# A count matrix built from groups of three chunks instead of two, with keys for a tile's own chunks

### Which function is being tuned?

```python
src = jax.random.randint(key2, (200000,), 0, 6250)
dst = (6250 * jax.random.uniform(key3, (200000,)) ** 2.0).astype(int32)
order = jnp.argsort(dst, stable=True); src = src[order]; dst = dst[order]
...
h = relu(layernorm(x)); x = x + L0(h, e16, src, dst)   # two rounds: message sums, GRU
h = relu(layernorm(x)); x = x + L1(h, edges)           # two normalized graph convolutions
h = relu(layernorm(x)); x = x + L2(h, edges, e16)      # mean of the neighbours, last edge's term
h = relu(layernorm(x)); x = x + L3(h, edges, e32)      # a small network on every edge, GRU
# all but the last need, for each node d, a segment sum over its edges:
#   sum of h[src[e]] for dst[e] == d   ==   A @ h,   A[d, s] = number of edges s -> d
```

### What was edited?

A group holds three chunks. Its comparison lays the chunks out one behind another instead of interleaved, and each key stands twice in memory, so that the innermost pair of the comparison is two equal keys. ScalarE writes keys only for blocks of 48 chunks from the tile's first chunk on, in a loop whose count is a new eighth column of the table; before the first tile it makes those of tiles 0 and 1 in full. A window's last matmul is the third product of its first group, held back to after the further groups; it carries the stop flag, and the product of zeros is gone. The first groups' buffers are now released by ScalarE before it evicts the window, not by TensorE. The number of further groups is the window's span of chunks divided by 3 instead of 2 (by 6 instead of 4, for the first four tiles).

```diff
--- before.py
+++ after.py
@@ -60,7 +60,7 @@
 WK = 7
 WP = NW // WK
 WC = NT * DW
-GW = 2
+GW = 3
 GF = 4
 GS = GF + 2
 WARM = 16
@@ -143,9 +143,9 @@
         late = sb("late", [P, 2 * CHP])
         lokey = x_flat[:, CHP:2 * CHP]
         dst_i = late[:, CHP:2 * CHP].bitcast(i32)
-        key_pairs = late[:, :].bitcast(f16).rearrange("p (c j) -> p c j", j=GW)
-
-        tile_tab = sb("tile_tab", [1, NT + 1, 7], i32)
+        keys = late[:, :].bitcast(f16).rearrange("p (c a) -> p c a", a=2)
+
+        tile_tab = sb("tile_tab", [1, NT + 1, 8], i32)
         win_tab = x_flat[0:1, 0:2 * NW].bitcast(i32).rearrange("o (t a w) -> o t a w", a=2, w=WT)
         flag = sb("flag", [1, 4], i32)
 
@@ -207,15 +207,16 @@
         src_hot = src_words.rearrange("p c k -> p (c k)").bitcast(u8).rearrange("p (c s) -> p c s", s=4 * NTQ)[:, :, 0:NT]
         src_byte = late[:, CHP:CHP + CHB]
         dst_word = build_part(CHB * 2).rearrange("p (c k) -> p c k", k=2)
-        hi_words = stat_w[:, VW:VW + GS * GW * WC // 4]
-        oh_hi_i = hi_words.bitcast(i32).rearrange("p (u j s k) -> p u j s k", u=GS, j=GW, k=2)
-        oh_hi = hi_words.bitcast(f8).rearrange("p (u j c) -> p u j c", u=GS, j=GW)
-        lo_end = NT * F16 + 2 * NW + WT * P * GW // 2
-        lo_words = [cand_flat[:, 0:P], cand_flat[:, P:2 * P], dif_flat[:, 0:P], dif_flat[:, P:2 * P],
-                    scr[:, lo_end:lo_end + P], scr[:, lo_end + P:lo_end + 2 * P]]
-        oh_lo = [a.bitcast(bf16).rearrange("p (s j) -> p s j", j=GW) for a in lo_words]
-        iota_w = scr[:, NT * F16 + 2 * NW:NT * F16 + 2 * NW + WT * P * GW // 2].bitcast(f16).rearrange(
-            "p (w s j) -> p w s j", w=WT, j=GW)
+        iota_at = NT * F16 + 2 * NW
+        lo_at = iota_at + WT * P // 2
+        hi_at = lo_at + GS * GW * P // 2
+        HI = GW * WC // 4
+        iota_w = scr[:, iota_at:lo_at].bitcast(f16).rearrange("p (w s a) -> p w s a", w=WT, a=2)
+        oh_lo = [scr[:, lo_at + u * GW * P // 2:lo_at + (u + 1) * GW * P // 2].bitcast(bf16).rearrange(
+            "p (j s) -> p j s", j=GW) for u in range(GS)]
+        hi_words = [stat_w[:, VW + u * HI:VW + (u + 1) * HI] for u in range(GS - 1)] + [scr[:, hi_at:hi_at + HI]]
+        oh_hi_i = [a.bitcast(i32).rearrange("p (j s k) -> p j s k", j=GW, k=2) for a in hi_words]
+        oh_hi = [a.bitcast(f8).rearrange("p (j c) -> p j c", j=GW) for a in hi_words]
         last_rows = scr[:, 0:NT * F16].rearrange("p (t f) -> p t f", f=F16)
         srch = x_flat[:, 0:CHP].bitcast(i32)
         dsub = lokey.bitcast(i32)
@@ -465,7 +466,7 @@
 
         def load_range(eng, t, which=(0, 1)):
 
-            lim = [(0, CH - 1), (1, GMAX), (0, NT * GMAX), (1, SMAX), (1, RBMAX), (1, RBG), (0, CH - 1)]
+            lim = [(0, CH - 1), (1, GMAX), (0, NT * GMAX), (1, SMAX), (1, RBMAX), (1, RBG), (0, CH - 1), (1, RBMAX)]
             k0, k1 = which[0], which[-1] + 1
             _, vals = nc.values_load_multi_w_load_instructions(
                 tile_tab[0:1, ds(t, 1), k0:k1].rearrange("o w a -> o (w a)"), engines=[eng.engine],
@@ -809,11 +810,19 @@
             act.activation(dinv[:, :], dinv[:, :], ACT.Sqrt).then_inc(s_sqd, 1)
             act.preload_act_table(ACT.Copy)
 
-            def tile_keys(t, b):
-
-                act.activation(key_pairs[:, b * CHP:(b + 1) * CHP, 0], lokey, ACT.Identity, bias=neg_base[:, ds(t, 1)])
-                act.activation(key_pairs[:, b * CHP:(b + 1) * CHP - 1, 1], lokey[:, 1:], ACT.Identity,
-                               bias=neg_base[:, ds(t, 1)]).then_inc(s_keys, 1)
+            def all_keys(t, b):
+
+                return act.activation(keys[:, b * CHP:(b + 1) * CHP, :], bc(lokey, 2), ACT.Identity,
+                                      bias=neg_base[:, t:t + 1])
+
+            def tile_keys(before, b):
+
+                lo, n = load_range(act, before, (6, 7))
+                with act.Fori(0, n) as g:
+                    c = first_chunk(act, lo, g, RBG * 2 * SC, CH - 1)
+                    act.activation(keys[:, ds(c + b * CHP, RBG * 2 * SC), :], bc(lokey[:, ds(c, RBG * 2 * SC)], 2),
+                                   ACT.Identity, bias=neg_base[:, ds(before + 1, 1)])
+                act.drain().then_inc(s_keys, 1)
 
             def build_tile(b):
 
@@ -822,6 +831,7 @@
                 for w in range(WT):
                     act.wait_ge(s_win, 1)
                     act.sem_inc(s_win, -1)
+                    act.sem_inc(s_woh[w % GF], 1)
                     act.activation(amat[b][:, :, w * DW:(w + 1) * DW],
                                    bank_w[w % GF][:, 0:WC].rearrange("p (s d) -> p s d", d=DW), ACT.Copy,
                                    scale=1.0 / SCALE, saturate=False).then_inc(s_winf[w % GF], 1)
@@ -829,11 +839,13 @@
 
             act.wait_ge(s_build, 1)
             act.sem_inc(s_build, -1)
-            tile_keys(0, 0)
+            all_keys(0, 0).then_inc(s_keys, 1)
+            all_keys(1, 1)
+            act.drain()
             with act.Fori(0, NT // 2) as i:
-                tile_keys(i * 2 + 1, 1)
+                tile_keys(i * 2, 1)
                 build_tile(0)
-                tile_keys(i * 2 + 2, 0)
+                tile_keys(i * 2 + 1, 0)
                 build_tile(1)
             build_tile(0)
             for b in range(NB):
@@ -1141,21 +1153,24 @@
                         pe.wait_ge(s_winf[i], 1)
                         pe.sem_inc(s_winf[i], -1)
 
-                        def group(u):
-                            pe.wait_ge(s_wsem, 1)
-                            pe.sem_inc(s_wsem, -1)
-                            for j in range(GW):
-                                m = pe.matmul(bank_w[i][:, 0:WC], oh_lo[u][:, :, j], oh_hi[:, u, j, :],
-                                              start=u < GF and j == 0, stop=False)
-                            m.then_inc(s_woh[u], 1)
-
-                        group(i)
+                        def product(u, j, **flags):
+                            return pe.matmul(bank_w[i][:, 0:WC], oh_lo[u][:, j, :], oh_hi[u][:, j, :],
+                                             **{"start": False, "stop": False, **flags})
+
+                        pe.wait_ge(s_wsem, 1)
+                        pe.sem_inc(s_wsem, -1)
+                        product(i, 0, start=True)
+                        for j in range(1, GW - 1):
+                            product(i, j)
                         with pe.If(more):
                             with pe.Fori(0, more):
                                 for u in (GF, GF + 1) if dense else (rest,):
-                                    group(u)
-                        pe.matmul(bank_w[i][:, 0:1], zrow_h[0:1, 0:P], zrow_h[:, 0:1], start=False,
-                                  stop=True).then_inc(s_win, 1)
+                                    pe.wait_ge(s_wsem, 1)
+                                    pe.sem_inc(s_wsem, -1)
+                                    for j in range(GW):
+                                        m = product(u, j)
+                                    m.then_inc(s_woh[u], 1)
+                        product(i, GW - 1, stop=True).then_inc(s_win, 1)
 
 
             pe.wait_ge(s_cst, 1)
@@ -1652,9 +1667,11 @@
                     def group(c, u):
                         v.wait_ge(s_woh[u], 1)
                         v.sem_inc(s_woh[u], -1)
-                        v.tensor_tensor(oh_lo[u], iota_w[:, k, :, :],
-                                        key_pairs[:, ds(c + b * CHP, 1), :].broadcast_to([P, P, GW]), ALU.is_equal)
-                        v.tensor_tensor(oh_hi_i[:, u, :, :, :],
+                        v.tensor_tensor(oh_lo[u].rearrange("p j (s a) -> p j s a", a=2),
+                                        iota_w[:, k, :, :].unsqueeze(1).broadcast_to([P, GW, P // 2, 2]),
+                                        keys[:, ds(c + b * CHP, GW), :].unsqueeze(2).broadcast_to([P, GW, P // 2, 2]),
+                                        ALU.is_equal)
+                        v.tensor_tensor(oh_hi_i[u],
                                         src_hot[:, ds(c, GW), :].unsqueeze(3).broadcast_to([P, GW, NT, 2]),
                                         dst_word[:, ds(c, GW), :].unsqueeze(2).broadcast_to([P, GW, NT, 2]),
                                         ALU.mult).then_inc(s_wsem, 1)
@@ -1740,6 +1757,7 @@
             v.tensor_copy(tile_tab[:, 0:NT, 1], rowi[:, 1, 0:NT])
             v.tensor_copy(tile_tab[:, 1:NT + 1, 2], rowf[:, 3, 0:NT])
             v.tensor_copy(tile_tab[:, 0:NT - 1, 6], rowp[:, 1:NT, 0])
+            v.tensor_copy(tile_tab[:, 0:NT - 1, 7], rowi[:, 3, 1:NT])
             link(v.tensor_copy(tile_tab[:, 0:NT, 4], rowi[:, 3, 0:NT]))
             v.wait_ge(s_zero, 1)
             v.sem_inc(s_tab, 3)
@@ -1769,7 +1787,9 @@
             v.sem_inc(s_vt, 1)
             link(v.tensor_tensor(end_row, end_row, first_row, ALU.subtract))
             link(v.tensor_scalar(end_row, end_row, 1.0, -1.0, ALU.max, ALU.add))
```

(9 more changed lines are left out.)

### Where does the old version spend its time?

One profiled execution on the slowest core, in us unless ns is written; L12 is line 12 of the kernel. 1 busy time (PEld: TensorE's weight loads), 2 busy tenths in 40 slices (PEclk: granted clock), 3 DMA queues, 4 the chain that ended last, 5 costly groups with the idle time before them and its releaser, 6 DMA issues. The chain is left out here.

```text
span 5981.7 us, 103510 instructions
## 1 busy us (share of the span) xinstructions
PE 3639.1 (61%) x26816; PEld 2610.6 (44%) x26817; DVE 2938.3 (49%) x7720; ACT 1102.6 (18%) x2165; POOL 2094.9 (35%) x2644
## 2 busy tenths in 40 slices
PE   4454376666776979899895344444444444444556
PEld 3443022222224979898894222333333333333335
DVE  5445676666655544313322344444545454454555
ACT  1222024456673022100011000000000000000002
POOL 4554500000000021111113665665666555555550
PEclk5555698888767989999996555555555555555557
DMA  2000000001113514344442122222222222222220
GB/s 117 0 0 0 3 17 28 33 33 44 44 50 118 187 65 161 135 166 172 161 156 72 46 51 51 54 54 53 56 54 58 54 53 55 52 56 54 58 61 24
DMA packets 173664, 404.76 MB, mean 68 GB/s; under 512 B 47902, under 2 KB 109481, under 8 KB 172809
## 3 DMA queue, kind: packets, MB, share of 16 engines
q1 hardware_dynamic: 52409, 259.35, 12.1%
q10 hardware_dynamic: 69360, 91.59, 5.5%
q0 software_dynamic: 51680, 51.82, 4.4%
HBM read 359.52 MB, written 43.07 MB: 67 GB/s over the span
## 5 line engine op out<-in xcount | busy, mean ns | idle before, releaser
L701 POOL DMA_INDIRECT scr<-ptable,src_i x1566 | 1526.0, 974 | 1076.1 <-POOLq L699 618.6
L670 POOL COPY late<-late 128x256 f32<-128x256 f32 (+1 forms) x65 | 26.0, 400 | 2273.7 <-POOLq L668 2273.7
L973 PE MATMUL ps_g<-arena 128*128 128x192 bf16 x1854 | 384.0, 357 | 542.6 <-issue 400.3
L1040 PE MATMUL ps_front<-scr,arena 128*128 128x192 bf16 x7203 | 611.8, 247 | 65.8 <-PEq L1038 65.8
L1040 PEld LDWEIGHTS ps_front<-scr,arena 128*128 128x128 fp8e4 x7203 | 600.5, 98 | 75.7 <-issue 73.6
L910 ACT ACTIVATE arena<-arena 128x384 f32<-128x384 f32 x309 | 161.5, 523 | 2494.4 <-ACTq L909 2106.3
L973 PEld LDWEIGHTS ps_g<-arena 128*128 128x128 bf16 x1854 | 228.2, 141 | 715.0 <-issue 705.6
L1657 DVE TENSOR_TENSOR stat_w<-arena 128x196 int32 x1350 | 480.0, 356 | 8.3 <-issue 8.3
L1040 PE MATMUL ps_front<-arena 128*128 128x192 bf16 x4802 | 405.6, 247 | 25.3 <-PEq L1038 25.3
L1148 PE MATMUL ps_front<-stat_w,cand 128*128 128x392 fp8e4 x784 | 242.2, 398 | 293.3 <-PEq L1146 290.9
L1040 PEld LDWEIGHTS ps_front<-arena 128*128 128x128 fp8e4 x4802 | 399.6, 98 | 29.2 <-issue 27.9
(11 more groups left out here) (374 smaller groups left out, 5910.0 us busy)
## 6 DMA issues: line engine op xcount, KB each, us to landing
arena<-a_dram SPq DMA_DIRECT2D x245, 784.0 KB, 4.3
arena<-low_dram ACTq DMA_DIRECT2D x309, 192.0 KB
a_dram<-arena SPq DMA_DIRECT2D x49, 784.0 KB, 3.3
arena<-in_e32g ACTq DMA_DIRECT2D x309, 96.0 KB
scr<-ptable,src_i POOLq DMA_INDIRECT x1566
arena<-in_e16p SPq DMA_DIRECT2D x1, 13387.5 KB, 35.0
x<-in_x_nm SPq DMA_DIRECT2D x1, 1664.0 KB, 8.3
out_nm<-x SPq DMA_DIRECT2D x1, 1664.0 KB
```

The lines of the kernel that those rows point to most:

```text
L701: pool.indirect_dma_start(grow[:, g % RING, j, :], None, ptable, bass.IndirectOffsetOnAxis(ap=src_i[:, g * GC + j:g * GC + j + 1], axis=0) ...
L973: last = pe.matmul(ps_d[:, m % 2, 0:3 * H], masks[:, m, :, j], msg_h[:, m, j, :, :], start=j == 0, stop=j == GC - 1)
L1040: last = pe.matmul(ps_z[b % 2][:, 0:3 * H], amat[b][:, i, :], hsp[k % 2][:, i, :], start=(i == 0), stop=(i == NT - 1))
```

### How fast was the old version?

| what | before |
|---|---|
| median of the timed runs | 5986.38 us |
| profiled execution, its own time | 5983.53 us |
| its span in the profile | 5981.7 us |
| VectorE busy over the span | 2938.3 us (49%) |
| TensorE busy over the span | 3639.1 us (61%) |
| ScalarE busy over the span | 1102.6 us (18%) |
| building A: first to last integer product on VectorE | 658.9 to 1842.8 us |

### What happened to the run time?

New time over old: 0.9558, so faster.

| | before | after |
|---|---|---|
| median of the timed runs | 5984.55 us (8 runs) | 5718.26 us (8 runs) |
| ratio, 95% interval | | 0.9558 (0.9546 to 0.9569) |
| span of the profiled execution | 5981.7 us | 5720.1 us |
| start of the build (first comparison on VectorE) | 658.6 us | 628.9 us |
| length of the build, first comparison to last integer product | 1184 us | 951 us |

The kernel became 266 us faster, 4.4%. Between the two profiled executions the build of the matrix became 233 us shorter. Another 30 us were gained before the build began, in a stage that the change touches only by a wider row of a table. What follows the build takes as long as before, to about 1 us.

A forecast was written before the change was run, and what follows sets the result against it. The build's VectorE and TensorE loop holds up everything later. Saved: 19 us pitch, about 100 further groups, perhaps 25 keys and zeros product; 20 lost. Sum 125 saved, predicted 5860 us, 8 in 10 between 5800 and 5930.

The forecast's parts named there:

- Counts and durations: Matrix build: about 1010 groups of three instead of 1350; comparison of 384 elements about 370 ns, integer product about 462 ns.
- the way to a slower kernel: Build's comparison falls to the integer product's rate, 560 ns, adding 0.19 us to 1010 groups: 6050 us; chance of slower 0.08.
- The growth of the pitch: VectorE in the build: undisturbed pitch rises from 0.59 to 0.77 us; 797 us against 778 us, 19 saved.
- The overlap of neighbours: VectorE's two operations in a build group, 293 + 355 ns, overlap their neighbours, so undisturbed pitch is 0.59 us.
- The further groups: Build: 340 further groups go, each without 0.3 us of branch, loop and buffer waits: about 100 us saved.
- The last tiles: Last 15 tiles of the build, hardly any further groups, pay 0.18 us a window; with half clock 20 us lost.
- Keys and closing product: Build: shorter key passes, which hold up evictions once a tile, and no product of zeros give perhaps 25 us.
- Half clock at tile starts: TensorE after a tile's start: three products need about 1.0 us and are waited for; with last tiles 20 us lost.

### Why the forecast had the right side and half the size

The main cause: VectorE's sequencer, and not its work on the data, set the pace of the matrix's build before, tile starts apart, with 0.62 us from one window's group to the next and 0.83 us into a further group of the same window. A third chunk in a group used time in which the engine had stood idle and cost 0.03 us, and the change cut the groups from 1350 to 1024. Putting groups of two back into the changed kernel cost 220 of the 265 us. One more semaphore increment in each group of the old kernel cost 120 us, while halving the comparison, 67 ns less in each group, gave 9 us.

- **Counts and durations: right.** The forecast had about 1010 groups; there are 1024. It had 370 ns for the comparison and 462 ns for the integer product; they take 352 and 458 ns. The comparison kept its rate with the new broadcast order, so the way to a slower kernel that was named (560 ns for it) did not occur.
- **The growth of the pitch: this step failed.** The pitch is the time from one group's start to the next. The forecast took it as the engine's time, two operations of 648 ns less some overlap, and let it rise from 0.59 to 0.77 us by the full growth of both durations. The first number was close to the measured 0.62 us by luck, for that was the sequencer's time: a wait, register operations for the addresses, two operations and a branch. The engine itself needed about 0.49 us for the pair, the shortest step in the trace. The added 0.16 us first filled that slack: 0.49 + 0.16 = 0.65 us, and the measured pitch became 0.64 to 0.65 us. So the forecast charged 0.18 us to each of 1010 groups, 182 us, where 0.03 us, some 31 us, was paid. These 150 us are what the forecast lacked most. The trace had said so: the 0.36 us product was followed by the next comparison only after 0.43 us.
- **The overlap of neighbours: too small.** The forecast let the two operations overlap by 58 ns (648 to 590). The shortest step of 0.49 us has them overlap by 157 ns, about 80 ns an operation. The kernel after has the same: the comparison of 384 elements lasts 0.35 us, and the product starts 0.27 us behind its start. The Trainium skill says so in "Perfetto Trace Analysis", section "Optimizing Scalar/DVE Operations": VectorE spends about 60 ns per instruction on data access in SBUF, and the profiled latency has about twice this, since half of it overlaps with the next instruction. This trace agrees in kind, with a somewhat larger part: from 128 elements (226 ns, in the kernel with the halved comparison) to 384 (352 ns) an element costs 0.49 ns, 189 ns for 384, which leaves about 80 of the 270 ns between starts, and 163 of the 352 ns of duration.
- **The further groups: dearer in the forecast than measured.** The forecast gave each of 340 groups that go away 0.3 us of branch, loop and buffer waits beside the 0.59 us of pitch, 303 us in all. By the steps of the trace a further group outside the dense tiles was worth 0.80 us, and 264 of them went, 211 us; the four dense tiles became 37 us shorter with 62 groups fewer. So this term was some 40 to 50 us too high, and hid a part of the error in the pitch.
- **The last tiles: not slower.** They were to pay 0.18 us a window for a larger first group. The last 15 tiles, from their first comparison to their last, took 244 us before and 222 us after. They had 24 further groups before and have none after.
- **Keys and closing product: 25 us forecast, 17 measured, but not from the keys.** With keys for all columns at every tile put back, the kernel took 5721.59 us against 5718.26. ScalarE had room for them. The 17 us are the difference of two runs that both have groups of two: the old kernel with the wider row, and the new one. Which of the closing product, the release by ScalarE and the contiguous weights gives them wasn't tried. In the last 15 tiles steps of more than 0.87 us fall from 56 to 30 between the two, which fits the closing product but does not show it.
- **Half clock at tile starts: it is there, and cost little more than before.** From 1420 to 1425 us the granted clock was 0.50 of 2.4 GHz, that is 1.2 GHz, after TensorE had executed no matmul from 1416 to 1420 us. There three products pace a window at 0.98 us, as had been estimated (comparisons at 1424.26 and 1425.24 us below). Before, two products and the closing one paced it at 0.88 us at the same granted clock (1650.55 to 1651.43). So the third product costs 0.10 us a window there, because the closing one is gone; the 20 us of the forecast were not measured by themselves.

```profile
1650.55 0.83 PE L1148 MATMUL ps_front<-stat_w,cand 128*128 128x392 fp8e4 x2
...
1651.43 0.83 PE L1148 MATMUL ps_front<-stat_w,dif 128*128 128x392 fp8e4 x2
```

```profile
1423.29 0.35 DVE L1670 TENSOR_TENSOR scr<-scr,late 128x384 bf16<-128x384 f16 x1
...
1424.26 0.36 DVE L1670 TENSOR_TENSOR scr<-scr,late 128x384 bf16<-128x384 f16 x1 [0.25 <-DVEq L1669]
...
1425.24 0.36 DVE L1670 TENSOR_TENSOR scr<-scr,late 128x384 bf16<-128x384 f16 x1 [0.25 <-DVEq L1669]
```

- **The table's row: not seen.** A row of eight words instead of seven makes the earlier statistics stage faster; alone in the old kernel it gave 28 us. The diff showed it as room for one more count.

By these runs the 265 us divide into 220 for the groups of three, 28 for the row and 17 for the rest. The three are differences along one chain of kernels, so that they add up says nothing more.

### What carries over to other kernels?

In a loop of short operations, compare the step from one start to the next with the duration in between. Where the next operation starts later than the last one ends, and it waits for no other engine, the sequencer may set the rate, and more data per instruction is then nearly free until the engine's own time reaches the sequencer's. The growth of a duration is to be added to the engine's own time, for which the shortest step in the trace is a guide, and not to the step that is seen most; the pitch is the larger of the engine's and the sequencer's time, not their sum. Two small probes settle it: one more semaphore increment in the loop, and one run with half the data.

### What did the hardware show that was not expected?

- A load of four to six words from a row of a table in SBUF into an engine's registers took 947 ns on GpSimd, 1182 on VectorE and 1327 on ScalarE (medians) with rows of seven words, and 320, 590 and 755 ns with rows of eight. Over 49 tiles that was 28 us of the kernel. Among the rows of seven words every fourth, at a multiple of 16 bytes from the table's start, was as fast as the rows of eight. A load of one word took about 300 ns with either.
- A semaphore increment that nothing waits for cost 89 ns a group in a loop that VectorE's sequencer paces (120 us over 1350 groups).
- Every second tile of the build starts 4 us later than the others, before and after alike. Two neighbouring tile starts of the kernel after:

```profile
1419.92 0.36 DVE L1670 TENSOR_TENSOR scr<-scr,late 128x384 bf16<-128x384 f16 x1 [6.18 <-DVEq L1669]
...
1433.38 0.36 DVE L1670 TENSOR_TENSOR scr<-scr,late 128x384 bf16<-128x384 f16 x1 [2.13 <-DVEq L1669]
```

Two tiles form one pass of the loop, and the longer start comes once a pass; over some 24 passes that is about 100 us that this change left where it was. In the trace after, every start holds a load of 32 words into VectorE's registers, the windows' table of that tile. In the short start it takes 2.1 us, nearly all of the idle time. In the long one it takes 3.0 to 3.4 us, and between the branch that closes the pass and the next instruction lie another 2.7 to 3.0 us in which the sequencer has no record. The cause was not tried.
